# To-and-fro sweeps with four h2 buffers, and five smaller changes, in a sandwich of Fourier attention and a ternary FFN

## What was changed

- The four sweeps go to and fro over the token tiles: the last two tiles of a sweep are the first two of the next and are not loaded again. In the last sweep there are four h2 buffers (two in regA, which is free then) and loads run four tiles ahead.
- The last h2 store (columns of tiles 62 and 63) is cut in four, one for each group of four token tiles, and the late 4/64 of the first h2 tile is loaded when the first of them is done.
- The square sums have a list of slots, four in each sweep; the last four are made in the last sweep, two tiles ahead of the matmuls. VectorE adds the four partial sums of a tile, and TensorE sums one matmul instead of four.
- The W_o fold takes both halves of the inverse transform in one matmul of 128 output rows instead of two of 64, and stores each result in two halves.
- x3 is made in two halves, and the transposes wait for each half on its own. In stage 2 the scale sum is asked for behind a tile's fourth output group, not its second; the mask is made at the tile's end.
- The last sweep's loads of f_scr and x2 are issued by GpSimd, into three buffer pairs instead of four; the last tile's final sum and store go by quarters.

```diff
+
+def tile_of(v):
+
+    q, i = divmod(v, 16)
+    return 15 - i if q % 2 else i
+
+
+
+RMS = [1, 5, 12, 15, 17, 20, 23, 29, 32, 35, 38, 41, 50, 53, 56, 59]
+
+
+def rms_slot(z):
+
+    v = z if z < 48 else z + 2
+    return v if v in RMS else None
+
+
+def h2_buffers():
+
+    buf, num, loads, count = [], [], [], [0] * 4
     for v in range(64):
-        if v and rms_at(v - 1):
...
-
-
-def rms_at(v):
-    q, t = divmod(v, 16)
-    return q < 3 and t % 3 == q
-
-
-RMS = [v for v in range(64) if rms_at(v)]
+        q, i = divmod(v, 16)
+        new = q == 0 or i >= 2
+        if v < 2:
+            b = v
+        elif not new:
+            b = buf[16 * q - 1 - i]
+        elif v < 50:
+            b = buf[v - 2]
+        elif v < 52:
+            b = v - 48
+        else:
+            b = buf[v - 4]
+        if new:
+            count[b] += 1
+            loads.append(v)
+        buf.append(b)
+        num.append(count[b])
+    return buf, num, loads
+
+
+HB, HN, HL = h2_buffers()
 AUX2 = scale_fills()
...
@@ -328,13 +365,15 @@
 
 
         h2t = [mb(60, 8192).rearrange("p (m c) -> p m c", m=NM),
-               mb(24, 8192).rearrange("p (m c) -> p m c", m=NM)]
+               mb(24, 8192).rearrange("p (m c) -> p m c", m=NM),
+               regA[:, 0:16 * KB].bitcast(BF16).rearrange("p (m c) -> p m c", m=NM),
+               regA[:, 16 * KB:32 * KB].bitcast(BF16).rearrange("p (m c) -> p m c", m=NM)]
         fst = mf(40, NT * 24)
         fcp = [mf(8 + 2 * i, 512) for i in range(4)]
         h4 = [mb(16 + 4 * i, 2048) for i in range(2)]
         part4 = [mf(56 + 2 * i, 512).rearrange("p (i c) -> p i c", i=4) for i in range(2)]
-        fin_f = [regA[:, 16 * i * KB:(16 * i + 8) * KB] for i in range(4)]
-        fin_x = [regA[:, (16 * i + 8) * KB:(16 * i + 16) * KB] for i in range(4)]
+        fin_f = [regA[:, 32 * KB:40 * KB], regA[:, 48 * KB:56 * KB], mf(0, 2048)]
+        fin_x = [regA[:, 40 * KB:48 * KB], regA[:, 56 * KB:64 * KB], mf(8, 2048)]
...
@@ -393,11 +432,7 @@
                         h = pe.matmul(bank(b)[:, k * P:(k + 1) * P], raw[r % NRAW][:, kk * P:(kk + 1) * P], Bq,
                                       start=True, stop=True)
                 else:
-                    rr, ob = divmod(j, 2)
-                    for ab in range(2):
-                        h = pe.matmul(bank(b)[64 * ab:64 * ab + 64, :], Binv[:, 64 * rr:64 * rr + 64],
-                                      raw[r % NRAW][:, ab * 1024 + ob * 512:ab * 1024 + ob * 512 + 512],
-                                      start=True, stop=True)
+                    h = pe.matmul(bank(b), Binv, raw[r % NRAW][:, j * 512:(j + 1) * 512], start=True, stop=True)
                 h.then_inc(s_aux, 1)
...
 
             def turn_x3(t):
-                pe.wait_ge(s_x3, t + 1)
                 for half in range(2):
+                    pe.wait_ge(s_x3, 2 * t + half + 1)
...
-                if o == 1 and t in PRE_AT:
+                if o == 3 and t in PRE_AT:
                     scale_sum(PRE_AT[t])
...
-                pe.wait_ge(s_rr, 4 * (r + 1))
-                for i in range(4):
-                    h = pe.matmul(bank(6 + b % 2)[:, 0:1], part4[r % 2][:, i, :], one_f,
-                                  start=(i == 0), stop=(i == 3))
-                h.then_inc(s_a2, 1)
+                pe.wait_ge(s_r1, r + 1)
+                pe.matmul(bank(6 + b % 2)[:, 0:1], part4[r % 2][:, 0, :], one_f, start=True, stop=True).then_inc(s_a2, 1)
 
             for v in range(64):
-                q, t = divmod(v, 16)
...
                 for m in range(NM):
                     if v == 0 and m == 60:
                         pe.wait_ge(s_hb, DMA)
-                    h = pe.matmul(bank(fbank(v)), h2t[v % 2][:, m, :], wp[q % 2][:, m, :],
+                    h = pe.matmul(bank(fbank(v)), h2t[HB[v]][:, m, :], wp[q % 2][:, m, :],
                                   start=(m == 0), stop=(m == NM - 1))
                 h.then_inc(s_pf, 1)
-                if v and rms_at(v - 1):
-                    rms_sum(v - 1)
+                if v >= 2 and rms_slot(v - 2) is not None:
+                    rms_sum(rms_slot(v - 2))
 
...
-                if o == 2 and t in PRE_AT:
-                    t_shm(PRE_AT[t])
                 if o != 3:
                     continue
+                if t in PRE_AT:
+                    t_scale(PRE_AT[t])
...
-                if rms_at(v):
-                    r = RMS.index(v)
+                if rms_slot(v) is not None:
+                    r = RMS.index(rms_slot(v))
                     for c in range(4):
                         ve.wait_ge(s_h4, 4 * r + c + 1)
                         if c == 0 and r >= 2:
                             ve.wait_ge(s_a2, AUX2_NO[("r", RMS[r - 2])] + 1)
                         ve.tensor_reduce(part4[r % 2][:, c, :], h4[c % 2].rearrange("p (m c) -> p c m", c=P),
                                          axis=AX.X, op=ALU.add).then_inc(s_rr, 1)
+                    p4 = part4[r % 2]
+                    ve.wait_ge(s_rr, 4 * (r + 1))
+                    ve.tensor_tensor(p4[:, 0:2, :], p4[:, 0:2, :], p4[:, 2:4, :], op=ALU.add).then_inc(s_r2, 1)
+                    ve.wait_ge(s_r2, r + 1)
+                    ve.tensor_tensor(p4[:, 0, :], p4[:, 0, :], p4[:, 1, :], op=ALU.add).then_inc(s_r1, 1)
...
-                ve.tensor_tensor(fx, fx, ff, op=ALU.add).then_inc(s_o, 1)
+                ve.wait_ge(s_f02, k + 1)
+                if k < 15:
+                    ve.wait_ge(s_f3, k + 1)
+                    ve.tensor_tensor(fx, fx, ff, op=ALU.add).then_inc(s_o, 1)
+                    continue
+                for c in range(4):
+                    if c == 3:
+                        ve.wait_ge(s_f3, k + 1)
+                    ve.tensor_tensor(fx[:, c * T:(c + 1) * T], fx[:, c * T:(c + 1) * T], ff[:, c * T:(c + 1) * T],
+                                     op=ALU.add).then_inc(s_o, 1)
...
-                se.activation(x3b[t % 2], x2t[t % 2].rearrange("p (c j) -> p j c", j=16), AF.Identity,
-                              bias=nr_z, scale=rs_z).then_inc(s_x3, 1)
+                for half in range(2):
+                    se.activation(x3b[t % 2][:, 8 * half:8 * half + 8, :],
+                                  x2t[t % 2].rearrange("p (c j) -> p j c", j=16)[:, 8 * half:8 * half + 8, :],
+                                  AF.Identity, bias=nr_z, scale=rs_z).then_inc(s_x3, 1)
...
             for v in range(64):
-                q, t = divmod(v, 16)
+                q, k = divmod(v, 16)
+                t = tile_of(v)
                 if q < 3:
                     t_sign(NFC + v)
                     t_abs(NFC + v)
-                if rms_at(v):
-                    r = RMS.index(v)
-                    se.wait_ge(s_hl[v % 2], DMA * (v // 2 + 1))
-                    if v == 0:
-                        se.wait_ge(s_hb, DMA)
+                if rms_slot(v) is not None:
+                    u = rms_slot(v)
+                    r = RMS.index(u)
+                    se.wait_ge(s_hl[HB[u]], DMA * HN[u])
                     for c in range(4):
                         if 4 * r + c >= 2:
                             se.wait_ge(s_rr, 4 * r + c - 1)
-                        se.activation(h4[c % 2], h2t[v % 2][:, 16 * c:16 * c + 16, :].rearrange("p m c -> p (m c)"),
+                        se.activation(h4[c % 2], h2t[HB[u]][:, 16 * c:16 * c + 16, :].rearrange("p m c -> p (m c)"),
                                       AF.Square).then_inc(s_h4, 1)
...
+
+
+            stores_done(gp, s_fs, 48)
+            for k in range(16):
+                t = tile_of(48 + k)
+                if k == 0:
+                    gp.wait_ge(s_pf, 48)
+                elif k == 2:
+                    gp.wait_ge(s_to, NFC + 48)
+                    gp.wait_ge(s_fb, 48)
+                elif k >= 3:
+                    gp.wait_ge(s_out[k % 3], DMA * (k // 3))
+                gp.dma_start(out=fin_f[k % 3][:, 0:3 * T], in_=f_scr[t].rearrange("p q d -> p (q d)")
+                             ).then_inc(s_fl[k % 3], DMA)
+                gp.dma_start(out=fin_x[k % 3], in_=x2_scr[t * P:(t + 1) * P, :]).then_inc(s_fl[k % 3], DMA)
...
+                    for rr in range(2):
+                        sp.dma_start(out=wo_scr[2 * half + ob, 64 * ab:64 * ab + 64, 2 * p + rr, :],
+                                     in_=ost[o % 4][64 * rr:64 * rr + 64, :]).then_inc(s_ost[o % 4], DMA)
...
             def h_load(v):
-                t = v % 16
-                if v >= 2:
-                    sp.wait_ge(s_pf, v - 1)
-                    if rms_at(v - 2):
-                        sp.wait_ge(s_h4, 4 * (RMS.index(v - 2) + 1))
+
+                users = [u for u in range(v) if HB[u] == HB[v]]
                 if v == 1:
                     sp.wait_ge(s_h, len(FF))
                     sp.wait_ge(s_to, NFC)
-                sp.dma_start(out=h2t[v % 2], in_=h2_scr[t]).then_inc(s_hl[v % 2], DMA)
-
-            for i in range(32):
+                elif not users:
```

(146 more changed lines are left out.)

23 lines of the change are left out of this document (6 added, 17 removed).

## The computation

```python
# layer norms have no affine part; 16 heads of 128
def attn(x):
    q  = (x @ W_q.T).reshape(B, S, 16, 128)
    kv = (x @ W_kv.T).reshape(B, S, 16, 128)
    qf, kvf = l2norm(fft(q)), l2norm(fft(kv))   # along the head's 128
    kvf = cumsum(kvf, axis=1)                   # along the sequence
    v = ifft(qf * kvf).real.reshape(B, S, D)
    return v @ W_o.T
def ternary(w):                                 # groups of 64 in a row
    scale = max(mean(abs(w)), 1e-8)
    return clip(round(w / scale), -1, 1) * scale
def ffn(x):
    h = square(relu(x @ ternary(W_fc).T))       # 2048 x 8192
    hn = h * rsqrt(mean(square(h)) + eps)
    return hn @ ternary(W_proj).T
x = x + layernorm(attn(layernorm(x)))
x = x + layernorm(ffn(layernorm(x)))
```

## The kernel as it stood

| | before |
|---|---|
| median of 3 runs | 2724.26 us (2721.4 to 2725.64) |
| the profiled execution: time, span of the slowest core | 2725.68 us, 2724.1 us |
| spans of the 8 cores | 2706.8 to 2724.1 us |
| TensorE busy | 2596.1 us (95%) |
| VectorE busy | 1907.0 us (70%) |
| ScalarE busy | 1186.8 us (44%) |
| GpSimd busy | 97.3 us (4%) |
| chain of waits by engine | TensorE 85%, DMA 6%, VectorE 4%, issue 3%, ScalarE 2% |
| moved by DMA | 388.48 MB, mean 143 GB/s |

### Its profile

How to read it: one execution, slowest core, us unless ns; L and a number is a source line. 1 busy time by engine, 2 the same in 40 slices (tenths; PEclk the granted TensorE clock), 3 DMA queues, 4 the chain that set the end, 5 groups by cost and what they waited for, 6 DMA issues and landing times.

```text
span 2724.1 us, 37274 instructions; the slowest of 8 cores (2706.8 to 2724.1 us)
## 1 busy us (share of the span) xinstructions
PE 2596.1 (95%) x12736; PEld 1215.4 (45%) x12736; DVE 1907.0 (70%) x2177; ACT 1186.8 (44%) x1309; POOL 97.3 (4%) x180
## 2 busy tenths in 40 slices
PE   5789999999989999999999999999999999997988
PEld 3344444444444444444444444444444444443433
DVE  4756666665666777777777777689998988993323
ACT  4754444433445444444444544444454444450000
POOL 0000000000000000000000000000000000000000
PEclk9999999999989999999999999999999999998999
DMA  9314444144432344444544444567677677668996
GB/s 223 121 17 79 94 97 94 27 155 147 140 124 101 70 93 79 92 79 80 98 78 91 80 84 88 100 185 223 192 195 211 195 217 210 200 182 289 307 330 240
DMA packets 133799, 388.48 MB, mean 143 GB/s; under 512 B 7792, under 2 KB 81904, under 8 KB 114672
## 3 DMA queue, kind: packets, MB, share of 16 engines
q1 hardware_dynamic: 106224, 293.82, 33.5%
q0 software_dynamic: 27392, 92.29, 20.5%
HBM read 390.27 MB, written 88.08 MB: 176 GB/s over the span
## 4 chain that ended last, share of the span: by engine, by line
PE 85%; DMA 6%; DVE 4%; issue 3%; ACT 2%; DVEq 0%; ACTq 0%; SPq 0%; POOLq 0%
PE pall L505 32%; PE pall L538 26%; PE pall L434 16%; PE pall L486 7%; DMA regM<-h_scr 5%; DVE gs L662 1%; DVE regM L804 1%; PE pall L393 1%; PE pall L398 1%; PE pall L470 1%; ACT regA L869 1%; PE pall L463 0%; DMA regB<-x_in 0%; PE pall L519 0%; DMA regM<-wkv 0%
## 5 line engine op out<-in xcount | busy, mean ns | idle before, releaser
L505 PE MATMUL pall<-regB,regM 128*128 128x512 bf16 x4096 | 894.3, 379 | 0.0
L505 PEld LDWEIGHTS pall<-regB,regM 128*128 128x128 bf16 x4096 | 400.7, 98 | 469.2
L434 PE MATMUL pall<-regA,regM 128*128 128x512 bf16 x2048 | 470.0, 384 | 13.9 <-ACT regA L869 13.8
L538 PE MATMUL pall<-regB,regM 128*128 128x512 bf16 x2048 | 450.7, 382 | 33.0 <-DMA regM<-h_scr 28.5
L662 DVE TENSOR_REDUCE gs<-regM 128x128 f32<-128x2048 bf16 (+1 forms) x128 | 466.0, 3640 | 0.1
L538 PE MATMUL pall<-regA,regM 128*128 128x512 bf16 x2048 | 446.5, 380 | 5.3 <-DMA regM<-h_scr 5.3
L991 ACT ACTIVATE regM<-pall 128x512 bf16<-128x512 f32 x256 | 152.6, 596 | 434.2 <-PE pall L505 431.4
L538 PEld LDWEIGHTS pall<-regB,regM 128*128 128x128 bf16 x2048 | 200.9, 99 | 280.0 <-issue 45.7
L538 PEld LDWEIGHTS pall<-regA,regM 128*128 128x128 bf16 x2048 | 200.9, 98 | 247.0 <-issue 9.1
L434 PEld LDWEIGHTS pall<-regA,regM 128*128 128x128 bf16 x2048 | 195.5, 99 | 253.6 <-issue 40.6
L941 ACT ACTIVATE regM<-regM 128x2048 bf16<-128x2048 bf16 x128 | 244.2, 1908 | 74.3 <-DVE regB L700 24.3
(11 more groups left out here) (91 smaller groups left out, 1805.2 us busy)
## 6 DMA issues: line engine op xcount, KB each, us to landing
regM<-h_scr SPq DMA_DIRECT2D x63, 2048.0 KB, 10.6
regM<-wfc POOLq DMA_DIRECT2D x64, 512.0 KB, 5.4
h_scr<-regM SPq DMA_DIRECT2D x32, 1024.0 KB, 6.8
regM<-wproj POOLq DMA_DIRECT2D x64, 512.0 KB, 7.3
regB<-x_in SPq DMA_DIRECT2D x16, 1024.0 KB, 9.1
regM<-x_in SPq DMA_DIRECT2D x16, 1024.0 KB, 6.8
x_scr<-regM SPq DMA_DIRECT2D x16, 1024.0 KB, 4.7
regA<-x_scr SPq DMA_DIRECT2D x16, 1024.0 KB, 18.6
```

The lines of the kernel that those rows point to most:

```text
L434: h = pe.matmul(bank(tt), wf[p % 2][:, k, tt * P:(tt + 1) * P], x1T[:, g, k, :], start=(k == 0), stop=(k == 15))
L505: h = pe.matmul(bank((n + 4) % 6), tern[m % 3][:, k, :], x3T[:, k, g * T:(g + 1) * T], start=(k == 0), stop=(k == 15))
L538: h = pe.matmul(bank(fbank(v)), h2t[v % 2][:, m, :], wp[q % 2][:, m, :], start=(m == 0), stop=(m == NM - 1))
```

## On the chip

The edit saved 2.8% of the run time.

The kernel after the change takes 2648.22 us (median of 4 runs, 2645.52 to 2650.27) against 2724.12 us (2721.4 to 2725.64): ratio 0.9719, 95% interval 0.9705 to 0.9733, 75.9 us less. The slowest core of the profiled execution spans 2647.9 us instead of 2724.1.

The account below looks back on a forecast made before the run. TensorE was taken as the bound, so only its own time and the waits before it count. Savings of 13 + 11 + 19 + 7 + 4.5 + 4 + 17 = 76 us, less 7 for new waits, gave 2655 us, range 2634 to 2684.

Parts of the forecast that it names:

- W_o fold, stage 1: Stage 1: half as many fold matmuls of the same 512 columns, 26.0 us of half-width matmuls, saving 13.0 us.
- scale sums, stage 2: Stage 2: three of four waits for VectorE's group sums go, about 4 us each plus 2.4 us restart, 19 us.
- x3 by halves, last output stores in quarters: Half an x3 tile earlier and quartered last stores were to give perhaps 4 us.
- sweeps 1 to 3: last h2 store: Storing by groups should hide stage 4's 5.3 us first-tile wait for h2 and some 2 us of slow restart.
- the wait for VectorE at the last sweep's start: With no square sum near the last sweep, a 4.5 us wait for VectorE should go.
- square sums, less 7 for new waits: Square sums become one matmul in four, saving 11.4 of 15.2 us; 7 us taken off for new waits, mostly on VectorE.
- matmuls of the last sweep: Last sweep: h2 loads are most of 28.5 us of waits; 17 us was taken as the gain.
- slow restart: Behind each scale-sum wait 32 matmuls took 9.35 us, where 64 take 13.83: 2.4 us each.
- The step that failed: Last sweep: DMA engines already full, 0.99 busy at 328 GB/s, so four h2 buffers alone bring little.
- one tile less (6.5 us) and a fuller start: Last sweep: what counts is 2 MB less to load, 6.5 us, and a fuller start; 17 us taken.
- a second queue crowds the h2 loads out: Last sweep: two load queues make each tile wait 5 us or more; 85 us lost, 2733 us; slower given 0.03.
- this place: Sweep 2, after slots 15 and 17: square sums stay close together, so about 4 us of the 28.5 remain.

## Afterwards

### Why the prediction was right, and the step of it that was wrong

The forecast was 2655 us (2634 to 2684) and faster; the kernel took 2648.2 us, 75.9 us less than before. By stretches:

| part | predicted, us | measured, us |
|---|---|---|
| W_o fold, stage 1 | -13 | 0.22 us x 64 = -14; the stage -16.0 |
| scale sums, stage 2 | -19 | -19.1 |
| x3 by halves, last output stores in quarters | -4 | stage 2 beyond the scale sums -2.3; the tail, +5.4, is in the last row |
| sweeps 1 to 3: last h2 store, the wait for VectorE at the last sweep's start, square sums, less 7 for new waits | -16 | -15.0 |
| matmuls of the last sweep | -17 | -29.6, with the tail -24.2 (in the median of the cores -22.2) |

**The main cause.** Three changes made most of the gain. The last sweep's h2 loads run ahead of its other transfers (18 us by the run that put only the four h2 buffers, with three buffer pairs for f and x2, into the kernel before: 0.9934 of its time). The scale sums no longer stop TensorE (put back alone, stage 2 grew by 19.1 us). One fold matmul instead of two frees 14 us of stage 1; this is read from the traces, no run took it back alone. The rest is square sums on TensorE, waits in the sweeps and one tile of 2 MB not loaded.

**The scale sums were read rightly, slow restart included, though two sizes that were off met in the sum.** The prediction took about 4 us of waiting and 2.4 us of slow restart for each of three scale sums, 19 us. Before, TensorE waited 4.7 us at each, 14.0 in all, and the 32 matmuls behind took some 2.4 us too long. With the sums put back the waits were 14.0 us again, but the restarts took 1.3, 2.0 and 2.4 us, less than the 7 of the forecast, and stage 2 grew by 19.1 us: that 19 was hit so closely is in part luck. The three rows below are of 25 us of stage 2 before, of the 4.6 us right behind the wait in it, and of 25 us of stage 2 after; the last three numbers are granted clock, DMA share and GB/s:

```profile
735.00:760.00 25.00, 20.34 (x95) 9.31 (x93) 12.81 (x19) 13.99 (x11) 0.53 (x1) 0.86 0.37 127
752.40:757.00 4.60, 4.55 (x12) 2.04 (x13) 0.51 (x1) 4.34 (x3) 0.00 (x0) 0.50 0.01 4
```

```profile
735.00:760.00 25.00, 24.53 (x139) 12.23 (x138) 19.38 (x32) 15.62 (x17) 0.53 (x1) 1.00 0.43 126
```

The granted clock is 0.50 right behind the 4.7 us in which TensorE had stood still, the lower of its two levels (1.2 GHz), and 1.00 (2.4 GHz) throughout where it did not stop. The Trainium skill, "TensorE: Matmul & The Clock Gate", part 1, has these two levels, with the lower one after idling; this trace agrees (0.50 against 1.00). An idle gap so costs more than its length: with the sums put back, three gaps of 14.0 us together made the stage 19.1 us longer.

**The fold's size was right, but not by the row it was taken from.** The prediction halved a busy time of 26.0 us. After the change the group's busy time is 24.3 us, since one of the new matmuls is shown as 379 ns long while the next starts 0.22 us after it. The stage still lost its 0.22 us at each fold. Half the count at the same number of columns was the right measure; half the busy time was not.

**The step that failed: that the DMA engines are already full in the last sweep, so that four h2 buffers alone bring little.** The engines were 0.99 busy in the middle of the last sweep, and the prediction therefore put the gain down to one tile less (6.5 us) and a fuller start. With the four buffers alone, at the same bytes (76.8 MB) and on the same queue, last sweep and tail fell from 262.3 to 240.0 us on the slowest core, and from 257.2 to 241.7 us in the median of the eight. The share was read in the wrong stretch. Before, h2 loads, loads of f and x2 and stores shared the engines, one h2 tile came 9.5 us late and most later ones 1.3 to 2.7 us, and when the last one had landed, 28 us of matmuls and a tail of 10.4 us were still to come with the engines 0.48 and 0.24 busy. With loads four tiles ahead h2 goes first, the matmuls run without a wait, and what has fallen behind is loaded and stored under the last matmuls (0.90 busy) and in a tail of 15.3 us. Same bytes, 320 GB/s instead of 293. What the prediction feared most, that a second queue crowds the h2 loads out, did not come: they cost TensorE 0.4 us in the last sweep of the whole change.

This also explains the tail, which the prediction had a little shorter (by storing the last output in quarters): it grew from 10.4 to 15.8 us with the whole change, as the last loads of f and x2 now land behind the last matmul. That is the other side of the same gain. Bytes count in the last sweep now: loading every tile again, one 2 MB tile of it in this sweep, cost 7.7 us there on the slowest core and 5.6 to 8.0 us in the median, where 6.6 us are 2.1 MB at its 319 GB/s. The Trainium skill's "HBM Reference", "Specifications (TRN2)", gives a core about 358 GB/s when both cores of a pair stream; here the engines of the profiled cores, with all eight cores running, were 0.98 to 1.00 busy at 314 to 324 GB/s in the long first stretch of the last sweep, so the means of these stretches stay under that figure. By the Trainium skill's "DMA: Bandwidth & Descriptors", "Issuing engines are not separate DMA queues", transfers started by different engines run on the same 16 DMA engines: the run with the final loads back on SyncE's queue agrees so far as its time (0.9729 of before, interval 0.9708 to 0.9750) can't be told from the whole change's (0.9719).

Bytes are not all that counts at the end. The chain that ended last goes round in the buffer pairs for f and x2, of which the change has three where there were four: a load of x2, the final sum, the store, and only then the next load into the same pair. Of this chain from 2405 us to the end, 76% is loads of x2 and stores of the output. Its last round:

```profile
2592.18 23.62 DMA regA<-x_scr
...
2619.52 9.35 DMA out<-regA
...
2629.91 11.43 DMA regA<-x_scr
```

The last load starts 1.0 us after that store has landed, and the engines are 0.87 and 0.82 busy in these last 44 us, not full. What a fourth pair would give is not shown; no run had one beside the four h2 buffers.

**The allowance for new waits was needed, in sweep 2 above all.** Sweeps 1 to 3 gave 15.0 us, where the parts of the prediction came to 23 before it took 7 off for new waits. Square sums at tiles 15 and 17 of the order lie two tiles apart, and the buffer of the second is released late. Timeline of after, all engines:

```profile
1984.66 14.42 DVE L842 TENSOR_REDUCE regM<-regM 128x128 f32<-128x2048 bf16 x4
...
1991.98 1.91 ACT L1064 ACTIVATE regM<-regM 128x2048 bf16<-128x2048 bf16 x1 [1.67 <-DVE regM L842]
...
1993.97 0.32 SPq L1194 DMA_DIRECT2D regM<-h_scr  x1
...
2004.79 1.44 PE L570 MATMUL pall<-regB,regM 128*128 128x512 bf16 x3 [6.75 <-DMA regM<-h_scr]
```

ScalarE's last square waits for VectorE's sums, the load is issued 0.1 us after it, and TensorE stands for 6.75 us and then needs 16.2 us for a tile of 13.8. The prediction knew of this place and left about 4 us to it; at 6.75 us and the slow restart it is 9 on the slowest core. Four cores waited 6.4 to 6.75 us there, the other four 4.0 to 4.2. This chain is read from the trace; no run moved those square sums.

**What stays open:** how much of the end the second queue gives (4 to 6 us of last sweep and tail in the median of the cores, none in the time that its interval can tell from nothing), what the three buffer pairs cost, and why four cores (0, 3, 4 and 7) took 236.4 to 238.1 us for last sweep and tail and the other four 232.0 to 233.6. The four are one core of each pair (0 and 1, 2 and 3, 4 and 5, 6 and 7), and so it is in all four executions of the changed kernel: one core of each pair took 7.0 to 12.4 us longer than the other, and which of the two it was changed from execution to execution. That points to something for which the two cores of a pair compete; what it is, is not shown.

### What to carry to other kernels

A DMA share of 0.99 in a stage's middle doesn't say that prefetch is worthless there: look at the share in the last stretch, behind the last load that the bottleneck engine needs, since engine time left idle there is what a better order of the same bytes can win. Load first what the long computation needs, and let loads and stores of the epilogue fall behind under it. Then look at what the end of the chain goes round in: a buffer that is stored from before it is loaded again can set the pace though the engines are not full. A wait of TensorE is to be costed with its slow restart, where the matmuls behind it show one, and a matmul that is removed by starts and not by busy time.

### What the runs showed of the hardware that was not expected

Two matmuls of 64 output rows each, with 512 columns (outputs on partitions 0 to 63 and 64 to 127 of one bank), took as long as two full ones: one full matmul in their place saved 0.22 us at each of 64 folds, and 0.22 us is the start-to-start time of a full 512-column matmul (64 in 13.81 us of stage 2 after). And the busy share does not fix the rate: with four buffers alone the engines moved 335 GB/s at 0.90 busy in the last 28 us of matmuls, and 322 GB/s at 1.00 in the 197 us ahead of them; why is not shown. And with all eight cores at the same work, one core of each pair was 7.0 to 12.4 us later than its neighbour in every execution of the changed kernel.
